# Separate step tables for the side work of the scan's last batch, in a kernel of scan, norm and mixture of experts

## The edit

The last batch gets tables of its own (`TENSOR_L`, `SCALAR_L`, `VECTOR_L`, `POOL_L`). In them the third batch's steps stand up to four groups earlier than before: TensorE's gates at groups 10 to 26 where they were at 12 to 30, the last products `u6` and `u7` on VectorE at 28 and 29 where they were at 30 and 31, GpSimd's scatters at 20 to 27 where they were at 22 to 29. The pieces `down0.0` to `down0.3` of the third batch stand at groups 27 to 30 and `down1.0`, `down1.1` at 31 ("own." marks a down piece of the batch just scanned). After the scan there remain `down1.2`, ahead of the last quad, and `down1.3`, behind it. The third batch's `down1` takes another bank of the accumulator.

```diff
--- before.py
+++ after.py
@@ -94,6 +94,22 @@
 POOL_0 = {17: ["delta"], 19: ["dx"]}
 
 
+TENSOR_L = {1: ["down0.1"], 2: ["down0.2"], 3: ["down0.3"], 4: ["turn0", "turn1"], 5: ["down1.0", "down1.1"],
+            6: ["down1.2", "down1.3"], 9: ["back0", "back1"], 10: ["logits", "g0"], 11: ["tokens", "g1"], 12: ["u0"], 13: ["u1"],
+            14: ["ranks"], 15: ["g2"], 16: ["g3"], 17: ["u2"], 18: ["u3"], 19: ["g4"], 20: ["g5"], 21: ["u4"],
+            22: ["u5"], 23: ["g6"], 24: ["g7"], 25: ["u6"], 26: ["u7"], 27: ["own.down0.0"], 28: ["own.down0.1"],
+            29: ["own.down0.2"], 30: ["own.down0.3"], 31: ["own.down1.0", "own.down1.1"]}
+SCALAR_L = {8: ["turn0", "turn1"], 10: ["back0", "back1"], 12: ["logits"], 13: ["twin"], 14: ["g0", "g1"], 16: ["ex"],
+            18: ["g2", "g3"], 22: ["g4", "g5"], 26: ["g6", "g7"]}
+VECTOR_L = {4: ["down0"], 5: ["turn0", "turn1"], 9: ["down1"], 10: ["back0", "back1"], 13: ["tokens", "first"],
+            14: ["second"], 15: ["u0"], 16: ["ranks", "u1"], 19: ["ex", "rows"], 20: ["u2"], 21: ["u3"], 24: ["u4"],
+            25: ["u5"], 28: ["u6"], 29: ["u7"]}
+POOL_L = {5: ["rstd"], 16: ["tok"], 20: ["score", "rows", "scatter0"], 21: ["scatter1"], 22: ["scatter2"],
+          23: ["scatter3"], 24: ["scatter4"], 25: ["scatter5"], 26: ["scatter6"], 27: ["scatter7"]}
+TENSOR_SIDE, SCALAR_SIDE = (TENSOR_0, TENSOR_AT, TENSOR_L), (SCALAR_0, SCALAR_AT, SCALAR_L)
+VECTOR_SIDE, POOL_SIDE = ({}, VECTOR_AT, VECTOR_L), (POOL_0, POOL_AT, POOL_L)
+
+
 SHARED_ACT = {18: 0, 21: 1, 24: 2, 27: 3}
 SHARED_POOL = {(0, 25): 0, (0, 28): 1, (1, 1): 2, (1, 3): 3}
 LAST_QUAD_AT = 2
@@ -104,18 +120,17 @@
 
 def side_steps(tables, b, n):
 
-    for name in tables[min(b, 1)].get(n, ()):
+    for name in tables[0 if b == 0 else 2 if b == LAST else 1].get(n, ()):
         m = b + (1 if name in PREP_STEPS else -2 if name in LATE else -1)
+        name = name.removeprefix("own.")
         if 0 <= m < NB:
             yield m, name
 
 
 
 LAST, REST = NB - 1, NB - 2
-AFTER = ([(REST, "down0.1"), (LAST, "quad"), (REST, "down0.2"), (REST, "down0.3"), (LAST, "turn0"), (LAST, "turn1")]
-         + [(REST, f"down1.{k}") for k in range(3)]
-         + [(LAST, "back0"), (LAST, "back1"), (REST, "down1.3"), (LAST, "logits"), (LAST, "g0"), (LAST, "tokens"),
-            (LAST, "u0"), (LAST, "g1"), (LAST, "u1"), (LAST, "ranks")]
+AFTER = ([(REST, "down1.2"), (LAST, "quad"), (REST, "down1.3"), (LAST, "turn0"), (LAST, "turn1")]
+         + [(LAST, n) for n in ("back0", "back1", "logits", "g0", "tokens", "u0", "g1", "u1", "ranks")]
          + [(LAST, n) for n in GATES[4:]]
          + [(LAST, f"down{i}.{k}") for i in range(2) for k in range(4)])
 
@@ -133,11 +148,11 @@
             use(0, name, 2 if name == "C" else BANK[name])
     for b in range(NB):
         for n in range(NG):
-            for m, name in side_steps((TENSOR_0, TENSOR_AT), b, n):
+            for m, name in side_steps(TENSOR_SIDE, b, n):
                 name, _, piece = name.partition(".")
                 if piece in ("", "0") and name in BANK:
-                    use(m, name, BANK[name])
-    k = 1
+                    use(m, name, 1 if (m, name) == (REST, "down1") else BANK[name])
+    k = 2
     for m, name in AFTER:
         name, _, piece = name.partition(".")
         if name != "quad" and piece in ("", "0"):
@@ -794,7 +809,7 @@
                         take_y(b - 1, 1)
                     if n == Y0_AT:
                         take_y(b, 0)
-                    for m, name in side_steps((SCALAR_0, SCALAR_AT), b, n):
+                    for m, name in side_steps(SCALAR_SIDE, b, n):
                         (prep if name in PREP_STEPS else post)(m, name)
                     if b == 0 and n in SHARED_ACT:
                         side, k = divmod(SHARED_ACT[n], DT)
@@ -1035,7 +1050,7 @@
                     elif n % 4 == 0:
                         drive((NG * b + n) // 4)
                     scan(b, n)
-                    for m, name in side_steps(({}, VECTOR_AT), b, n):
+                    for m, name in side_steps(VECTOR_SIDE, b, n):
                         post(m, name)
 
             def split(j):
@@ -1260,7 +1275,7 @@
                         alone(po)
                         po.tensor_tensor(out=wg_lo[:, side, k, :], in0=wg_raw[:, side, k, :],
                                          in1=wg_hi[:, side, k, :].bitcast(F32), op=ALU.subtract).then_inc(wg_ready, 1)
-                    for m, name in side_steps((POOL_0, POOL_AT), b, n):
+                    for m, name in side_steps(POOL_SIDE, b, n):
                         post(m, name)
             for name in ("rstd", "tok", "score", "rows"):
                 post(LAST, name)
```

## The program it belongs to

```python
# x: (4, 512, 256) f32
xp = einsum('bld,pd->blp', x, W_x)                       # delta_p, B, C
delta = softplus(einsum('blr,dr->bld', delta_p, W_dt) + b_dt)
h = exp(delta * A) * h + (delta * B) * x                 # along the 512 steps, 16 states per channel
y = (h * C).sum(states) + x * D
x = layernorm(x + y)
top_logits, top_indices = top_k(x @ router_w, 2)         # which two experts take a token
combined = sum over k of score_k * (silu(x @ w1g[e]) * (x @ w1u[e])) @ w2[e]
shared = (silu(x @ w_gate) * (x @ w_up)) @ w_down        # inner width 1024
x = layernorm(x + combined + shared)
```

## Baseline

| what | value |
|---|---|
| time, median of 3 (lowest to highest) | 608.4 us (607.48 to 612.49) |
| profiled execution, its own time | 598.92 us |
| profiled execution, span of its trace | 597.1 us |
| TensorE matmul busy | 467.1 us (78%) |
| VectorE busy | 406.8 us (68%) |
| GpSimd busy | 295.7 us (50%) |
| ScalarE busy | 269.5 us (45%) |
| mean granted clock of TensorE | 0.867 |

### One profiled run, no edit

The page is one execution under the profiler, slowest core; times in us unless marked ns, Lnnn a source line. Parts: engine busy times, 40 slices in busy tenths (PEclk is TensorE's granted clock), DMA queues, the critical chain, the costliest instruction groups (busy, mean ns, idle before and its releaser), DMA issues. The chain is left out here.

```text
span 597.1 us, 7971 instructions
## 1 busy us (share of the span) xinstructions
PE 467.1 (78%) x1950; PEld 314.4 (53%) x1950; DVE 406.8 (68%) x539; ACT 269.5 (45%) x426; POOL 295.7 (50%) x258
## 2 busy tenths in 40 slices
PE   5882466758899488795888999799999999999600
PEld 1310012335356254463556787588788878888400
DVE  0699989998999979989885667444445344444235
ACT  4548539637585466355672633322223223222104
POOL 0267999747959369764692140033333333333414
PEclk9565666869979699888998999999999999999955
DMA  8899999998999979999938445577777777776484
GB/s 317 273 297 306 351 257 259 258 314 243 277 252 286 254 186 267 261 248 328 291 126 339 190 142 190 138 164 159 164 178 173 166 164 161 160 170 154 74 282 141
DMA packets 96507, 133.70 MB, mean 224 GB/s; under 512 B 13632, under 2 KB 53696, under 8 KB 95168
## 3 DMA queue, kind: packets, MB, share of 16 engines
q1 hardware_dynamic: 89312, 123.84, 73.2%
q0 software_dynamic: 7152, 9.34, 9.0%
HBM read 105.47 MB, written 31.24 MB: 229 GB/s over the span
## 5 line engine op out<-in xcount | busy, mean ns | idle before, releaser
L1254 POOL TENSOR_TENSOR hc<-h,cc 128x512 f32<-128x512 f32 x128 | 161.2, 1277 | 91.8 <-DVE h L913 88.9
L913 DVE TENSOR_TENSOR_SCAN h<-bank,wide_dx 128x512 f32<-128x512 f32 x128 | 150.2, 1210 | 13.6 <-ACT bank L790 10.1
L641 PE MATMUL bank<-w,xbT 128*128 x468 | 117.5, 400 | 2.3 <-DVE ab L1132 1.0
L790 ACT ACTIVATE bank<-wide_delta,aneg 128x512 f32<-128x512 f32 x120 | 80.1, 687 | 35.7 <-DVE h L913 34.6
L641 PEld LDWEIGHTS bank<-w,xbT 128*128 128x128 f32 x468 | 85.1, 188 | 19.6 <-issue 3.0
L1142 DVE STREAM_TRANSPOSE aT<-abp 128x512 f32<-128x512 f32 x38 | 41.7, 1099 | 56.8 <-DMA abp<-act_quarters 55.8
L1277 POOL DMA_INDIRECT acc_rows<-ob,lst x20 | 31.2, 1560 | 93.6 <-ACT ob L858 89.8
L660 PE MATMUL bank<-w,aT 128*128 x312 | 74.0, 380 | 4.3 <-DVE aT L1142 4.3
L896 DVE TENSOR_TENSOR wide_dx<-wide_dx,bank 128x2048 f32<-128x2048 f32 x31 | 70.5, 2273 | 3.7 <-DMA wide_dx<-delta_rows 3.5
L660 PEld LDWEIGHTS bank<-w,aT 128*128 128x128 f32 x312 | 58.6, 189 | 15.2 <-issue 6.3
L858 ACT ACTIVATE ob<-bank,lst 128x256 f32<-128x256 f32 x39 | 18.6, 476 | 101.2 <-PE bank L660 101.2
(11 more groups left out here) (145 smaller groups left out, 537.1 us busy)
## 6 DMA issues: line engine op xcount, KB each, us to landing
wide_dx<-delta_rows SPq DMA_DIRECT2D x124, 256.0 KB
wide_delta<-delta_rows SPq DMA_DIRECT2D x120, 256.0 KB
act_quarters<-ab SPq DMA_DIRECT2D x38, 256.0 KB
abp<-act_quarters SPq DMA_DIRECT2D x38, 256.0 KB, 2.8
w<-in_w SPq DMA_DIRECT2D x6, 1024.0 KB, 9.2
xb<-slots SPq DMA_DIRECT2D x39, 128.0 KB
w_raw<-in_w SPq DMA_DIRECT2D x8, 512.0 KB, 5.5
odd_rows<-in_empty SPq DMA_DIRECT2D x1, 2176.0 KB, 17.6
```

The costliest lines, as they stand in the source:

```text
L641: mm = nc.tensor.matmul(dst[i % 2][:, :], xbT[:, i % 2, x, k, :], w1_flat[:, ds(base + ((w * DT + k) * 2 + half) * INTER, INTER)], start=( ...
L790: act_(decay, delta, ACT.Exp, scale=aneg[:, n:n + 1]).then_inc(decay_ready, 1)
L913: nc.vector.tensor_tensor_scan(out=h[:, n % 4, :], data0=da[(NG * b + n) % 3][:, :], data1=wide[1][(NG * b + n) // 4 % RING][:, n % 4, :], ...
L1254: po.tensor_tensor(out=hc[:, n % 8, :], in0=h[:, n % 4, :], in1=cc[:, b % 2, :], op=ALU.mult).then_inc(hc_ready, 1)
```

## Timing with the edit

The kernel now needs 0.86% more time.

| what | before | after |
|---|---|---|
| median of 26 runs each (lowest to highest) | 606.1 us (599.36 to 614.04) | 610.94 us (604.63 to 620.93) |
| mean of the same 26 runs | 605.8 us | 612.1 us |
| ratio, 95% interval | | 1.0086 [1.0052, 1.0119] |
| profiled execution, span of its trace | 597.1 us | 613.1 us |
| VectorE busy | 406.8 us | 402.4 us |

The ratios leave out each kernel's slower executions, so a ratio can differ from that of the medians. The two profiled executions lie further apart than the medians do: the last batch of the scan already began at 241.76 us in the one and at 234.89 us in the other, 6.9 us that arose in code which the change leaves alone, mostly in waits of VectorE for broadcast loads (`wide_dx`): 11.1 us in the trace after, 3.5 us in the trace before. What is compared from here on is therefore stretches counted from the start of the last batch.

The account below looks back on a forecast made before the run. Behind the scan one chain was taken to bound the kernel: last quad, `turn`, norm, `back`, router, then a full TensorE. Terms 0.8 + 1.8 + 1.8 - 1.5 gave about +3 us: 611 us, range 603 to 616.

Parts of the forecast that it names:

- scan time I hold equal: Scan, before the tail: its time taken as unchanged, so no term for it in the sum.
- forecast 2.4 us earlier: Last product in the scan: two groups earlier, two scans of 1.2 us, so done at about 308.6 instead of 310.9.
- the order on TensorE: Between `u7` and `turn`: in-order down pieces and two quads put `turn` at about 321.8, 0.8 us later than before.
- the emptied gap: Between `turn` and `back`: TensorE idles some 5 us without filler; `back` and the gates start slowly, about 1.8 us.
- 1.8 us for a slow start behind the wait for `u7`: Down pieces behind `u7`: x16 took 5.41 us behind such a wait where 0.22 us each gives 3.6.
- 1.5 us given back for GpSimd's earlier scatters: GpSimd's scatters, moved earlier: a gain of 1.5 us, subtracted in the sum.

## Afterwards

### Why the forecast met the time and missed where it comes from

The kernel became slower, 610.94 us beside 606.1, where 611 had been forecast from 608.4. The main cause is a line of work on TensorE that starts late and leaves a gap behind it. The moved down pieces (matmuls of the third batch's way down through the shared expert) stand ahead of the last quad (the matmuls that finish the last batch's y), and 13.3 us of TensorE's work lie between VectorE's last product `u7`, which they need, and `turn`, the first step of the last batch's norm. `u7` comes late, because VectorE's scan waits 8.5 us for ScalarE's decay where it waited 2.2. Behind `turn` TensorE stands empty for 5.88 us and then runs at half clock, which costs 3.3 us. From the start of the scan's last batch to the first expert matmul pass 142.7 us instead of 134.8. The forecast had the line and the gap, and not the late `u7`.

- **The step that failed: "scan time I hold equal".** The last batch of the scan takes 79.7 us instead of 75.5 in two traces of each kernel, and `u7`, forecast 2.4 us earlier, is done 77.45 us after the start of the batch instead of 76.05. ScalarE works in order, and its table puts three of the shared expert's gates (`g2`, `g4`, `g6`) two groups behind the step of VectorE that each of them needs, where three groups lay between before. ScalarE waits there, can't make the next decay, and VectorE's scan waits for the decay. With only ScalarE's gates and four of VectorE's products put one to two groups later in the changed kernel, that wait vanished and the batch took 73.2 us. The Trainium skill, TensorE: Matmul & The Clock Gate, section Architectural detail: the array is 16× 32×32, not 1× 128×128, says of ScalarE and VectorE that they take their instructions strictly first in, first out; the trace agrees, with the decay at 290.34 us behind gates that waited until 288.42. The forecast had looked at how many groups earlier each engine's step stands, and not at the distance between one engine's step and the other's that it needs.
- **Right: the order on TensorE.** The forecast put 13.2 us of TensorE's work in line between `u7` and `turn`; 13.3 us passed (319.21 to 332.55). So five pieces taken out of the tail, 8.9 us of work, brought `turn` no nearer: it stands 11.09 us behind the scan's end, 10.64 before. The Trainium skill, TensorE: Matmul & The Clock Gate, section Step-by-step: what each phase is for, states it as "The MATMULs themselves stay in program order"; the trace agrees, with the last quad 8.3 us behind the scan while its operand was ready at 1.6 us.
- **Right in kind, too small: the emptied gap.** With the filler gone TensorE idles 5.88 us between `turn` and `back`, the last step of that norm on TensorE ("some 5 us" was forecast), and then runs at a granted clock of 0.50, the lower level, through `back`, router and first gate. The forecast gave this 1.8 us, from a batch of matmuls behind a wait of only 3.07 us in the kernel before, where the clock averaged 0.84 over the stretch. It cost 0.7 us up to the router, 2.1 us from there to the gate behind `tokens` and 0.4 us behind that, 3.3 us together (rounded). With three pieces put back into the gap and one behind `back`, the clock there was 1.00 and the tail from the scan's end to the first expert matmul 53.3 us instead of 63.0.
- **Wrong: 1.8 us for a slow start behind the wait for `u7`.** It was priced from that same wait of 3.07 us. The waits were 1.23 and 1.01 us, the clock stayed at 1.00, and the pieces took 0.23 us each (x18 in 4.15 us).
- **Wrong: 1.5 us given back for GpSimd's earlier scatters.** GpSimd's last hc (its product with C), which the last quad needs, was done 1.6 us behind the scan's end instead of 4.4, but only because the scan ended later: counted from the start of the batch it came at 81.3 us instead of 79.8. And the last quad stood in TensorE's line behind down pieces until 8.3 us behind the scan.

That the forecast met 611 to 0.1 us is in part luck. The kernel before took 606.1 us over 26 executions and not 608.4, so a rise of about 3 us was forecast and one of 4.8 came; two wrong terms, +1.8 and -1.5, nearly cancelled.

The two causes can't be added up. With the earlier steps alone, without the moved pieces, the last batch was as long as in the changed kernel, yet last batch and tail together took 134.5 us beside 134.8, and the kernel 607.44 us beside 607.44: in the kernel before the last quad waits for GpSimd (3.07 us), and most of the longer scan hides under that wait. In the changed kernel `turn` hangs on `u7` instead, and the waits of the scan count: taking them out alone saved 6.7 us of the two stretches, and putting the filler back alone 9.7 us, but both together 13.7 us, as GpSimd then came last again.

The two stretches are 4.2 + 3.7 = 7.9 us longer in the traces. The medians differ by 4.8 us, the means by 6.3 us, and the interval of the ratio reaches to 7.2 us. The rest of a run spreads by over 10 us from one execution to the next, which may cover the difference; it was not taken apart further. With both causes undone the kernel took 599.14 us beside 610.38, so together they are at least the whole of the loss; how much of the outcome is due to each is read from the stretches, not from times.

### What to carry to other kernels

When a step is moved in one engine's list, look at the distance to the step of another engine that it waits for: an in-order engine that also feeds the critical loop must not reach a side step before its operand is due. How far apart the two must stand depends on how far that engine can work ahead (three decays here) and on what else the loop's engine has to do meanwhile. Work that fills a gap on an engine inside a latency-bound chain cost nothing there, and taking it out gained nothing and lost 3.3 us to the lower clock; put in line ahead of the instruction that starts that chain, it cost most of its length (7.4 us of pieces, and `turn` 6.6 us later than with the pieces back in the gap). Where the stretches repeat to hundredths while whole runs spread by percents, judge a change by its stretches first.

### What the runs showed of the hardware

- TensorE's clock was at 0.50 for `back`, router and first gate after 5.88 us of idling, and stayed at 1.00 behind waits of 1.23 and 1.01 us. In the kernel with ScalarE's gates later and the filler back, waits of 1.96 and 0.72 us with a quad of 1.06 us between them were followed by `turn` at 0.50.
- Executions of one program ranged over 599 to 614 us, while a stretch of 75 us repeated to 0.02 us. Most of the spread seen in eight traces lay in the batches before: the last batch began between 231.2 and 241.8 us, with VectorE's waits for broadcast loads between 2.1 and 11.1 us in total. The stretch behind the first expert matmul lay between 227.4 and 231.1 us.
- Where ScalarE switched between the exponential and the gates' function, the table load took 1.28 us and nothing was lost beside it: the gate at 288.42 ended at 289.02, the load began at 289.04, the decay at 290.34.
